# The state product of a chunk on 32-column tiles, kept by head and copied into a block-diagonal state

**Profile.** One profiled execution on the slowest core, in us unless ns is written; L12 is line 12 of the kernel. 1 busy time (PEld: TensorE's weight loads), 2 busy tenths in 40 slices (PEclk: granted clock), 3 DMA queues, 4 the chain that ended last, 5 costly groups with the idle time before them and its releaser, 6 DMA issues.

```text
span 1937.1 us, 27488 instructions
## 1 busy us (share of the span) xinstructions
PE 1872.8 (97%) x9914; PEld 1533.2 (79%) x9914; DVE 1079.4 (56%) x2558; ACT 838.3 (43%) x1686; POOL 434.8 (22%) x438
## 2 busy tenths in 40 slices
PE   6879999999999999999999999999999999999997
PEld 5557777787777787787777778778999999999875
DVE  3555664563564563464464444443666666666566
ACT  4334444343244233234244233112666666666554
POOL 1301001101001001101100100120456566565322
PEclk9999999999999999999999999999999999999999
DMA  8987667746466448537647456787688999898697
GB/s 292 356 285 278 226 219 254 256 171 243 170 212 255 169 159 297 185 129 283 211 147 272 177 191 233 260 321 254 200 249 264 280 263 268 256 265 265 135 282 201
DMA packets 140869, 456.84 MB, mean 236 GB/s; under 512 B 17200, under 2 KB 17344, under 8 KB 123968
## 3 DMA queue, kind: packets, MB, share of 16 engines
q1 hardware_dynamic: 90720, 251.70, 36.7%
q0 software_dynamic: 49584, 203.33, 34.2%
q10 hardware_dynamic: 432, 0.07, 0.0%
HBM read 332.99 MB, written 122.04 MB: 235 GB/s over the span
## 4 chain that ended last, share of the span: by engine, by line
PE 89%; DMA 4%; DVE 4%; ACT 1%; issue 1%; SPq 1%; ACTq 0%; DVEq 0%
PE banks L801 25%; PE banks L803 24%; PE banks L802 24%; PE banks L880 5%; PE banks L893 2%; PE banks L1006 2%; PE banks L899 2%; PE banks L887 1%; DMA out<-x 1%; PE banks L1012 1%; PE banks L844 1%; DMA att_w_split<-att_w_lo 1%; DMA att_w_lo<-att_w_split 1%; PE banks L874 1%; DMA ffn_w_raw<-w_ffn 1%
## 5 line engine op out<-in xcount | busy, mean ns | idle before, releaser
L801 PE MATMUL banks<-xT_hi,ffn_gate_up_hi_lo 128*128 128x512 f32 x704 | 294.1, 418 | 8.0 <-DMA xT_lo<-xt_scratch 3.5
L803 PE MATMUL banks<-xT_hi,ffn_gate_up_hi_lo 128*128 128x512 f32 x704 | 276.3, 392 | 0.0
L802 PE MATMUL banks<-xT_lo,ffn_gate_up_hi_lo 128*128 128x512 f32 x704 | 275.6, 391 | 0.0
L1083 ACT COPY q_one_head<-qT 32x128 f32<-32x128 f32 x512 | 150.9, 295 | 127.7 <-PE banks L880 96.6
L801 PE MATMUL banks<-moe_gu_hi,moe_xT_hi 128*128 128x352 f32 x568 | 189.4, 333 | 0.0
L803 PE MATMUL banks<-moe_gu_hi,moe_xT_lo 128*128 128x352 f32 x568 | 183.3, 323 | 0.0
L802 PE MATMUL banks<-moe_gu_lo,moe_xT_hi 128*128 128x352 f32 x568 | 182.6, 322 | 0.0
L801 PEld LDWEIGHTS banks<-xT_hi,ffn_gate_up_hi_lo 128*128 128x128 f32 x704 | 132.8, 189 | 46.1 <-issue 7.4
L687 POOL DMA_INDIRECT ffn_out<-moe_y,moe_x x71 | 123.8, 1743 | 164.8 <-DMA ffn_out<-moe_y,moe_x 55.1
L802 PEld LDWEIGHTS banks<-xT_lo,ffn_gate_up_hi_lo 128*128 128x128 f32 x704 | 132.7, 188 | 33.8 <-issue 8.4
L803 PEld LDWEIGHTS banks<-xT_hi,ffn_gate_up_hi_lo 128*128 128x128 f32 x704 | 132.6, 188 | 28.5
(11 more groups left out here) (320 smaller groups left out, 4057.3 us busy)
## 6 DMA issues: line engine op xcount, KB each, us to landing
ffn_gate_up_hi_lo<-ffn_gate_up_split SPq DMA_DIRECT2D x66, 1024.0 KB
ffn_down_hi_lo<-ffn_down_split SPq DMA_DIRECT2D x66, 512.0 KB, 4.6
att_w_hi<-att_w_split SPq DMA_DIRECT2D x112, 256.0 KB, 4.4
att_w_lo<-att_w_split SPq DMA_DIRECT2D x112, 256.0 KB, 5.2
x_normed_by_expert<-x_normed POOLq DMA_DIRECT2D x26, 771.0 KB, 16.8
ffn_w_raw<-w_ffn SPq DMA_DIRECT2D x44, 384.0 KB, 6.0
ffn_gate_up_split<-ffn_gate_up_hi_lo SPq DMA_DIRECT2D x11, 1024.0 KB, 5.8
x_in<-x SPq DMA_DIRECT2D x32, 256.0 KB, 6.8
```

The lines of the kernel that those rows point to most:

```text
L801: pe.matmul(out_ap, l_hi, r_hi, start=start, stop=False)
L802: pe.matmul(out_ap, l_hi, r_lo, start=False, stop=False)
L803: return pe.matmul(out_ap, l_lo, r_hi, start=False, stop=stop)
L1083: op = act.copy(qz[r, g % 2, j, :], qT[r, g, c * P:(c + 1) * P])
```

**Old kernel.**

| | before |
|---|---|
| time, median of 3 runs | 1942.9 us (1940.12 to 1944.24) |
| span of the profiled execution | 1937.1 us |
| TensorE (PE) busy | 1872.8 us, 97% |
| weight loads (PEld) busy | 1533.2 us, 79% |
| VectorE (DVE) busy | 1079.4 us, 56% |
| ScalarE (ACT) busy | 838.3 us, 43% |
| GpSimd (POOL) busy | 434.8 us, 22% |
| share of the chain that ended last | PE 89%, DMA 4%, DVE 4% |

**Computes.**

```python
def step(S, inp):
    qb, kb, vb = inp
    inter = jnp.einsum('bhcd,bhde->bhce', qb * decay_q[None, :, :, None], S)
    scores = jnp.einsum('bhcd,bhed->bhce', qb, kb) * dmask[None]
    intra = jnp.einsum('bhce,bhed->bhcd', scores, vb)
    S_new = lam_c[None, :, None, None] * S + jnp.einsum('bhcd,bhce->bhde', kb * decay_k[None, :, :, None], vb)
    return (S_new, inter + intra)
S0 = jnp.zeros((b, h, d, d), dtype=q.dtype)
_, out = jax.lax.scan(step, S0, (qc, kc, vc))
```

**Patch.**

`ST` is computed per head: 16 matmuls of 128x32 weights and 32 moving columns put the four heads of a group on four 32-column tiles of the array, and all results into the first 128 columns of the bank. A compact state `heads_state` (128 x 4 x 32) is decayed, the product is added to it (in the first chunk of a sequence it is copied), and four copies put its 32-row strips into the diagonal blocks of `state`. The mask `blk` and `state_new` are gone; the transposed logits, which shared the memory of `state_new`, have a buffer of their own.

```diff
-        blk = sb("own_block", [P], scope=phase1)
...
-        state_new = sb("state_new", [G, P], scope=phase1)
+        heads_state = sb("state_by_head", [G, HD], scope=phase1)
+        rows = sb("logits_T", [TOK], scope=phase1)
...
-        lgT = state_new[:, :, :].rearrange("p g d -> p (g d)")
+        lgT = rows
...
-        N_CONST, N_LATE = 3, 11
+        N_CONST, N_LATE = 3, 10
...
             elif kind == "ST":
                 c, = args
                 for g in range(G):
-                    gs = slice(g * P, (g + 1) * P)
-                    mm = pe.matmul(b[:, gs], kd[:, gs], v[:, c, gs], start=True, stop=True)
+                    for j in range(GH):
+                        own = slice(g * P + j * HD, g * P + (j + 1) * HD)
+                        mm = pe.matmul(b[j * HD:(j + 1) * HD, g * HD:(g + 1) * HD], kd[:, own], v[:, c, own], start=True,
+                                       stop=True, skip_group_check=True)
...
             elif kind == "ST":
-                chain(ve, ve.tensor_tensor(state_new[:, :, :], chunked(b),
-                                           blk[:, :].unsqueeze(1).to_broadcast([P, G, P]), ALU.mult))
-                for g in range(G):
-                    op = ve.scalar_tensor_tensor(out=state[:, g, :], in0=state[:, g, :], scalar=lam[:, g:g + 1],
-                                                 in1=state_new[:, g, :], op0=ALU.mult, op1=ALU.add)
+                product = b[:, 0:G * HD].rearrange("p (g d) -> p g d", d=HD)
+                if args[0] or a % (SEQ // TOK):
+                    chain(ve, ve.tensor_tensor(heads_state[:, :, :], heads_state[:, :, :],
+                                               lam[:, :].unsqueeze(2).to_broadcast([P, G, HD]), ALU.mult))
+                    chain(ve, ve.tensor_tensor(heads_state[:, :, :], heads_state[:, :, :], product, ALU.add))
+                else:
+                    chain(ve, ve.tensor_copy(heads_state[:, :, :], product))
+                for j in range(GH):
+                    r = slice(j * HD, (j + 1) * HD)
+                    op = ve.tensor_copy(state[r, :, r], heads_state[r, :, :])
...
-            for dst, src in ((mask, t_mask), (dq, t_dq), (dk, t_dk), (lam, t_lam), (blk, t_blk), (rank, t_rank),
+            for dst, src in ((mask, t_mask), (dq, t_dq), (dk, t_dk), (lam, t_lam), (rank, t_rank),
                              (route, t_route), (ids, t_ids)):
```

More of the change, by code:

```diff
@@ L404, with build @@
 R_W = R_SUM + R
-def build(nc, x, w_att, w_ffn, w_gu, w_dn, w_router, b_qk, b_v, b_out, t_mask, t_dq, t_dk, t_lam, t_blk, t_ident,
+def build(nc, x, w_att, w_ffn, w_gu, w_dn, w_router, b_qk, b_v, b_out, t_mask, t_dq, t_dk, t_lam, t_ident,
           t_rank, t_newton, t_route, t_ids, out):
@@ L1671, in decay_tables @@
     dk = np.exp(-slope[head][None, :] * (P - 1 - pos)[:, None])
-    own = (pos[:, None] // HD == pos[None, :] // HD).astype(np.float64)
     lam = np.ascontiguousarray(np.exp(-slope * P)[head].reshape(G, P).T)
@@ L1679, in decay_tables @@
         "lam": lam.astype(f),
-        "blk": own.astype(f),
         "ident": np.eye(P, dtype=f),
@@ L1734 @@
         "b_qk": b[:2 * D].reshape(8, P).T, "b_v": b[2 * D:], "b_out": A(L0_attn_b_out),
-        "t_mask": t["mask"], "t_dq": t["dq"], "t_dk": t["dk"], "t_lam": t["lam"], "t_blk": t["blk"],
+        "t_mask": t["mask"], "t_dq": t["dq"], "t_dk": t["dk"], "t_lam": t["lam"],
         "t_ident": t["ident"], "t_rank": t["rank"], "t_newton": t["newton"], "t_route": route_table(), "t_ids": (np.arange(P)[:, None] + P * np.arange(NCH + SUB)[None, :]).astype(np.int32),
```

**Outcome.** About level: a run takes 0.36% less time than it did.

| | before | after |
|---|---|---|
| time, median | 1940.3 us (12 runs) | 1930.9 us (12 runs) |
| ratio, 95% interval | | 0.9964 (0.995 to 0.9977) |
| span of the profiled execution | 1937.1 us | 1924.8 us |
| PE busy | 1872.8 us | 1858.3 us |
| DVE busy | 1079.4 us | 1066.7 us |

The changed kernel is faster: by the ratio (1 - 0.9964) x 1940 = 7.0 us, interval 4.5 to 9.7 us; the medians are 9.4 us apart, inside that interval. The last row is summed over the records of the trace, from the first record of a state product to the next instruction of TensorE, 32 times, with any wait in between.

A forecast was written before the change was run, and what follows sets the result against it. The prediction took TensorE to bound the kernel from 170 to 1160 us, with VectorE's order mattering in 64:170. TensorE's +2 us and VectorE's -2 us summed to 0, giving 1943 us, range 1936 to 1952.

The forecast's parts named there:

- Where the change acts: Attention work, 32 state products: from 170 to 1160 us TensorE, busy 980.9 of 990 us, counts; in 64:170 VectorE's order matters.
- TensorE's term: State product on TensorE: 0.89 to 1.01 us a piece, at most +3.8 us over 32, likeliest about +2 us.
- VectorE's term: State update on VectorE: 1.2 to 1.5 us in all, about 0.4 us less a chunk, nearly all off the path.
- The 2 us to be won back: Inner product's waits for probsT, 11.9 us in 7 times: some 7 x 0.3 = 2 us back.
- The strongest way to the other side: State product: 32-column matmuls don't hide weight loads, 42 ns a record, 14 us added, 1957 us; slower overall given 0.23.
- The sum: Whole kernel: +2 - 2 = 0, so 1943 us, range 1936 to 1952; the same given 0.62.

**Why the time fell, and where the prediction went wrong.**

**The main cause.** The state product on TensorE, made for each of 32 chunks, became short: sixteen products of 32 moving columns on 32-column tiles in place of four of 128. In the chain of waits it takes 0.39 us instead of 0.89 us, 14.8 us instead of 28.7 us over the 32 chunks, and from 170 us on, where most of these products stand, TensorE is busy 99% of the time. With only this part of the change, and VectorE's masked update left as it was, the kernel was 7.4 us faster than before (ratio 0.9962); the whole change is 7.0 us faster (0.9964). With VectorE's part and TensorE's piece padded to about its old length, the ratio was 1.0011, with an interval that includes 1.

**Where the change acts: right.** The prediction said that from 170 us on TensorE's time is what counts. With the sixteen products made four times over, the pieces grew by 41.0 us over the change and the kernel by 38 us (some 30 to 46). Time put into this piece comes out at the end. For time taken out this holds with exceptions: at four of the 28 state products behind 170 us the next matmul now waits 0.39 us for VectorE to free its bank, and hardly anything is saved there.

**TensorE's term: wrong, and this is the step that failed.** The piece was expected at 0.89 to 1.01 us, likeliest +2 us over the kernel, by likening it to the inner product on the same tiles, which has the same 32 records (two for each float32 matmul) and takes 1.01 us. The difference between the two, 32 moving columns against 128, was named and then given no weight: 1.01 us was taken as a cost of instructions and weight loads, which fewer columns leave as it is. It is a cost of moving columns. With the new products moving 128 columns the piece took 1.01 us and the kernel was slower than before (ratio 1.004); with 32 columns it took 0.39 us. Between these two, a record costs 31.6 ns and 12.2 ns, so the 96 columns more cost 19.4 ns. And it needs neighbouring products on different tiles: with the loops exchanged, so that four products in a row use the same tile, the piece took 0.83 us and the ratio was 1.0006. The Trainium skill has the mechanism in "TensorEngine Tiling (Array Packing)" (Key Properties): different tiles can load weights and multiply in parallel. The trace agrees, 12 ns a record against 26.

The Trainium skill, in "TensorEngine Tiling (Array Packing)" (Instruction Overhead), gives each matmul about 60 cycles of overhead, so that one of a single moving column lasts as long as one of 60. Taken as the spacing of records, 32 of them would take 32 x 60 / 2.4 GHz = 0.80 us, an estimate from that page. The trace agrees where four products in a row use the same tile, 0.83 us. With the tiles in turn the piece took 0.39 us, and 64 products in a row took 1.23 us, 19 ns a product or 9.6 ns a record, below the 25 ns of 60 cycles; there the measurement decides, and 60 cycles isn't the spacing.

**VectorE's term: right in direction, small in size.** Forecast was 0.4 us less a chunk; an update went from 1.87 to 1.56 us, 0.3 us less. The 2 us to be won back were worked out as 7 waits of the inner product for the masked scores (probsT), 11.9 us in all. That row was misread: it counts the weight loads' waits beside the matmuls', and the matmuls alone waited 4 times, 5.2 us. In the trace this wait fell to 3.4 us, but it can't be put down to VectorE's part: with that part in place and the state product longer it was 4.9 and 3.2 us in two padded kernels and 5.2 us with the loops exchanged, and 5.6 us with TensorE's part alone, which was still as fast as the whole change. A gain of 2 us lies below what the times can tell.

**The strongest way to the other side: it didn't come.** A slower product, through loads that short matmuls don't hide, was priced at 42 ns a record and 1957 us. No row stood behind the 42 ns; a record took 12 ns.

**The sum.** The prediction set +2 against -2 us, 1943 us with a range of 1936 to 1952; the time was 1930.9 us. It started from a median of three runs, 1942.9 us; with twelve the kernel before has 1940.3 us, so 2.6 us of the distance are the starting point. With the measured piece the first term would have been -13.9 us instead of +2 us. With the neighbours it is -13.0 us, as a matmul of the other width starts about 0.1 us later on either side of the piece: between full-width matmuls a state product saves 0.32 us and not 0.50 us, and behind the inner product, on 32-column tiles itself, 0.60 us.

Of these 13.0 us, 7.0 (4.5 to 9.7) arrived. The profiled executions show 12.3 us, and the last state product starts 10.5 us earlier (1149.47 for 1159.96 us); but the profiled execution of the change is the fastest of its twelve, 1927.7 us against a median of 1930.9 us, so this pair flatters the change. TensorE's wait for the loads of the attention weights is 11.1 us in all instead of 7.2 us, and at the load near 129 us it came 1.9 us earlier and started 0.9 us earlier. It isn't shown, though, that the change makes this wait longer: the same wait was 9.7 and 14.3 us in two kernels whose state product wasn't shorter than before (128 moving columns; padded). The granted clock shows no added loss there either: from 128 to 134 us it was 0.50 before and 0.59 after. Where the remaining 6 us (3 to 9) went stays open. The same holds for the run with 128 moving columns, 7.8 us slower than before where the pieces with their neighbours say 4.2 us.

**What to carry to other kernels.**

A product of which only the diagonal blocks are wanted can be made block by block on column tiles, and it pays if both sides shrink, the weights and the moving columns; with narrow weights and all columns moving it lost 0.4% here. Let neighbouring products go to different column tiles: the same sixteen products took 0.39 us with the tiles in turn and 0.83 us with four in a row on one tile. When a piece is priced by a neighbour with the same count of instructions, settle first which size the neighbour's time comes from, by two rows that differ in that size alone. And count the neighbours: a narrow piece between full-width matmuls made them about 0.2 us longer together, and behind another narrow one it saved 0.60 us here and not 0.32 us.

**What the hardware showed that was not expected.**

- The change between full-width matmuls and those on 32-column tiles has a price at either end: 0.32 us instead of 0.23 us from the last full-width matmul to the first narrow one, and 0.56 us instead of 0.47 us from the first full-width one behind to the next piece.
- Thirty-two records of narrow float32 products took 0.39 us, 12.2 ns each, with the tiles in turn; with four times as many in a row most pieces took 1.23 us, 9.6 ns a record.
- Four times the products at the start of the kernel, where the DMA engines are full, brought stalls of TensorE in the middle of a piece, with no data to wait for (3.62 us in the one shown), so that a piece there took up to 5.1 us. What stalled it wasn't tested. In that kernel 110 packets of the instruction queue were moved, 86 in the changed kernel and 80 before.
- Padding of 4 records, with 128 weight columns and 144 moving ones, took 0.49 us in one place and 0.69 us right behind the inner product on 32-column tiles; with 104 moving ones it took 0.43 and 0.62 us.
